# A Perceiver layer on one core: query tiles made inside the cross-attention loop, FFN weights transposed inside the latent-attention steps

## The chip, the cores and the metric

The kernel runs on one core of a Trainium2 chip. The metric is the device time of one execution in microseconds (us), as the median of several runs. Engines are named as in the profile: PE (TensorE matmul), PEld (its weight load), DVE (VectorE), ACT (ScalarE), POOL (GpSimd), SP (SyncE, which only issues transfers here).

## What is computed

The reference takes x (16 batches x 64 tokens x 512), a context (16 x 1601 x 128) and a mask (64 x 1601), and adds three blocks to x, each on a layer-normed x:

```
x = x + xattn(layernorm(x), ctx, ctx, mask)   # 32 query heads, 8 key heads, head size 16, softmax over 1601
x = x + attn(layernorm(x))                    # 128 heads: latent size 64, content size 4, rope part 64
x = x + ffn(layernorm(x))                     # 512 -> 1792 -> 512, gelu; weights and activations rounded
                                              # to fp8 with one scale for each row and 128 columns
```

Tokens are worked on as 8 tiles (PAIRS) of 128 rows, two batches each.

## The kernel before

The program is one stream for each engine, synchronised by semaphores written by hand; every engine works through its own list in order. It has four stages.

**Cross-attention, set-up** (first block of `phase_cross_attention`, L1051 to L1215). x is loaded in four pieces, DVE takes the norm statistics of all 8 tiles, and for each tile t it makes the normalised query, its bf16 rounding and the remainders (L1162 to L1173); ACT repeats them into six "terms" of 16 columns for each head (a product of two float32 numbers as six products of bf16 parts), POOL subtracts the last term from tile 2 on (L1119), PE transposes 32 heads (L1215), and ACT and DVE copy the result out of PSUM (L1187, L1153) into q_stackT, which holds the queries of the whole problem. POOL meanwhile splits the keys of batch 0 into three bf16 parts (`split`, L998 to L1008) and stores them.

**Cross-attention, loop** (second block). A unit is one batch and key head, 128 units in all, each with two halves h of 128 query rows. For a unit PE computes scores (L1345), DVE adds the mask and takes the maximum (`add_max`, L1446, into one of four shift buffers), POOL negates and shifts (`move`, L1258), PE transposes the shifted scores in 7 chunks through a ring of 3 PSUM banks (`turn`, L1366, chunk 3 is the short tail of L1360), ACT exponentiates each chunk (`exp`, L1490), PE multiplies by the values (`pv`, L1380) into the bank opsum, ACT copies that bank (`take`, L1495), PE transposes it back (`back`, L1394), DVE and ACT finish (`output`, `norm`). Even and odd steps differ: in an even step PE runs scores h0, 5 chunks, scores h1, the last 4 chunks, `back`; in an odd one scores h0, 5 chunks, scores h1, and `pv` of two units. Two steps make a pair. POOL also splits the keys of the next batch, in the first four units u of each batch: part 0 after the moves of u=0, parts 1 and 2 after u=1, part 3 after u=2, parts 4 and 5 after u=3; it issues the stores of the parts and the load of the batch after that.

**Latent attention** (`phase_latent_projections`, `phase_latent_attention`). Norm of the 8 tiles, transposes (L345), down, rope-key and up projections (L353, L364, L372); then 64 steps q of two heads each. In a step PE runs rope half 0 (L508), two `back`, transposes of the last step's probabilities (L534), rope half 1, transposes again, scores (L525), values (L544). In the steps from 2 to 58 DVE also rounds one 128x512 piece of the FFN weights in each two steps (`weights`, 9 stages, 28 pieces, result in wdone), SP stores it to a scratch (L448) and loads the first 14 back (L452).

**FFN** (`phase_ffn`). PE transposes the heads and multiplies by wo (L893, L918), transposes the 28 weight pieces through two PSUM banks (L893 with wslots, ACT copies at L874 and L880; 18 pieces before the first tile, 10 after the second), and then for 8 tiles: up (L930), the transposes of the rounded activations, down (L940). DVE adds, normalises and rounds (`quantise_x`, `add_bias`, `quantise_h`, `finish`), ACT has gelu (L858).

## Time and profile before

| | |
|---|---|
| runs | 1911.46, 1911.98, 1912.22 us; median 1911.98 |
| profiled execution | 1911.09 us, span 1909.5 us |
| busy share of the span | PE 95%, DVE 67%, ACT 44%, POOL 35% |
| set-up of cross-attention | 0 to 52.8 us |
| cross-attention loop | 52.8 to 885.9 us |
| projections | 887.9 to 934 us |
| latent attention | 938.0 to 1631 us |
| FFN | 1631.5 us to the end |

The time is that of the run; the span is from the first to the last instruction in its profile, and 1.6 us lie around it. Busy time is no measure of how near PE is to its peak; what counts is whether PE has gaps at a place, and what released it there.

### The profile page before, as it was taken

The numbers are of one execution on the slowest core, as the hardware profiler recorded it, in microseconds if no ns is written. First come the engines' busy times: TensorE is split into PE (matmuls) and PEld (weight loads), VectorE is DVE, ScalarE is ACT, GpSimd is POOL, SyncE is SP. The second block draws the span as 40 slices with busy tenths as digits, with TensorE's granted clock in tenths as the row PEclk, the third lists the DMA queues.
The fourth block names the chain that finished last, engine by engine and source line by source line (L and its number), as shares of the span: only waits on it lengthen the run. The fifth ranks groups of instructions, "written<-read, shape, count | busy, mean of one in ns | idle before, by whom it ended". The sixth has DMA issues, their size and how long they took to land. (4 is left out here: it accounts for less than half of the span.)

```text
span 1909.5 us, 46556 instructions
## 1 busy us (share of the span) xinstructions
PE 1813.8 (95%) x16704; PEld 1155.4 (61%) x16704; DVE 1271.3 (67%) x2122; ACT 849.0 (44%) x1824; POOL 676.2 (35%) x702
## 2 busy tenths in 40 slices
PE   3799999999999999996999999999999999899998
PEld 3577767766766776774365555556565555454553
DVE  8566666666566666664377777777777775479874
ACT  5466666666666666664323233232323233241111
POOL 4677777777777777752000000000000000000000
PEclk9899999999999999998999999999999999999999
DMA  4233434443444444331412121211111110010000
GB/s 149 84 112 116 117 118 118 119 124 116 118 120 120 123 120 122 103 84 40 149 45 68 60 59 55 68 60 51 47 49 51 49 40 21 13 65 6 12 11 17
DMA packets 118316, 148.78 MB, mean 78 GB/s; under 512 B 48064, under 2 KB 80448, under 8 KB 118272
## 3 DMA queue, kind: packets, MB, share of 16 engines
q1 hardware_dynamic: 112128, 115.45, 21.0%
q0 software_dynamic: 6144, 32.79, 4.9%
q8 instruction: 21, 0.34, 0.1%
q14 instruction: 23, 0.19, 0.0%
HBM read 106.50 MB, written 35.40 MB: 74 GB/s over the span
## 5 line engine op out<-in xcount | busy, mean ns | idle before, releaser
L1446 DVE CUSTOM_DVE_ANT_0 shift<-scores,maskrow 128x1601 f32<-128x1601 f32 x256 | 467.7, 1827 | 316.5 <-PE scores L1345 316.5
L1490 ACT ACTIVATE probsT<-tring 128x512 f32<-128x512 f32 (+1 forms) x896 | 444.3, 571 | 152.6 <-PE tring L1366 135.8
L1258 POOL TENSOR_SCALAR shift<-shift,negmax 128x1601 f32<-128x1601 f32 x256 | 410.5, 1607 | 202.2 <-DVE negmax L1446 198.2
L508 PE MATMUL rope_ps<-xT,wslot 128*128 128x512 f32 x1024 | 467.7, 600 | 4.7 <-DMA wslot<-in_wq_rope 4.7
L1366 PE MATMUL tring<-ident,shift 128*128 128x128 f32 x3072 | 393.2, 278 | 10.9 <-POOL shift L1258 8.3
L1366 PEld LDWEIGHTS tring<-ident,shift 128*128 128x128 f32 x3072 | 334.6, 141 | 49.4 <-ACT probsT L1490 14.2
L508 PEld LDWEIGHTS rope_ps<-xT,wslot 128*128 128x128 f32 x1024 | 185.0, 190 | 204.0 <-issue 203.9
L489 POOL COPY vpair<-vnat 64x32 f32 (+1 forms) x256 | 53.0, 207 | 670.2 <-PE out_ps L544 616.9
L1345 PE MATMUL scores<-kslot,qslot 96*128 96x512 bf16 (+1 forms) x1024 | 218.7, 336 | 13.4 <-DVE negmax L1446 7.6
L688 ACT ACTIVATE aprobs<-aprobs 128x512 f32<-128x512 f32 x128 | 80.6, 630 | 258.4 <-DVE aprobs L618 258.4
L1380 PE MATMUL opsum<-probsT,vslot 128*17 128x256 f32 x3072 | 185.6, 380 | 0.6 <-issue 0.6
L608 DVE COPY qb<-rope_ps 64x512 f32<-64x512 f32 x128 | 88.9, 695 | 134.9 <-PE rope_ps L508 133.0
L683 ACT COPY qa<-rope_ps 64x512 f32<-64x512 f32 x128 | 74.0, 578 | 218.5 <-PE rope_ps L508 218.5
L1345 PEld LDWEIGHTS scores<-kslot,qslot 96*128 96x128 bf16 x1024 | 88.1, 97 | 98.2 <-DVE negmax L1446 20.7
L1380 PEld LDWEIGHTS opsum<-probsT,vslot 128*17 128x17 f32 x3072 | 79.6, 97 | 66.4 <-issue 15.8
L930 PE MATMUL up_ps<-w0T,rowT 128*128 128x512 f32 (+1 forms) x256 | 101.3, 542 | 2.7 <-ACT rowT L870 2.7
L1495 ACT COPY outT<-opsum 128x512 f32<-128x512 f32 x64 | 37.5, 585 | 145.7 <-PE opsum L1385 145.7
L940 PE MATMUL down_ps<-w1T,hT 128*128 128x512 f32 x224 | 99.1, 600 | 1.1 <-ACT hT L872 1.1
L618 DVE TENSOR_TENSOR aprobs<-score_ps,rmax 128x512 f32<-128x512 f32 x128 | 88.5, 692 | 5.9
L613 DVE TENSOR_REDUCE rmax<-score_ps 128x8 f32<-128x512 f32 x128 | 87.3, 682 | 5.0 <-PE score_ps L525 5.0
L525 PE MATMUL score_ps<-ka,qa 68*64 68x64 f32 x2048 | 84.7, 225 | 0.0
L534 PEld LDWEIGHTS tr_ps<-ident,aprobs 128*128 128x128 f32 x512 | 61.8, 141 | 34.3 <-issue 33.8
(152 smaller groups left out, 1947.6 us busy)
## 6 DMA issues: line engine op xcount, KB each, us to landing
kparts_scratch<-kpart POOLq DMA_DIRECT2D x48, 400.2 KB, 4.9
kslot<-kparts_scratch SPq DMA_DIRECT2D x128, 150.1 KB
wslot<-in_wq_rope SPq DMA_DIRECT2D x64, 256.0 KB, 2.6
vslot<-in_ctx_v SPq DMA_DIRECT2D x128, 110.5 KB, 2.2
kfull<-in_ctx_kT POOLq DMA_DIRECT2D x16, 800.5 KB, 8.3
kslot<-kparts_scratch SPq DMA_DIRECT2D x128, 100.1 KB
wdeq_scratch<-wdone SPq DMA_DIRECT2D x28, 256.0 KB, 2.0
wslots<-wdeq_scratch SPq DMA_DIRECT2D x28, 256.0 KB, 3.0
```

The costliest lines, as they stand in the source:

```text
L508: last = nc.tensor.matmul(rope_ps[half][:], wslot[s][:, ch, :], xT[:, ch, half * 512:(half + 1) * 512], start=(ch == 0), stop=(ch == DC - 1))
L608: v.tensor_copy(q_rows[1][s][ROPE:, half * 512:(half + 1) * 512], rope_ps[half][ROPE:, :]).then_inc(rope_dve[half], 1)
L613: v.tensor_reduce(rmax[h][:], score_ps[h][:], AX_X, ALU.max).then_inc(max_ready[h], 1)
L618: v.tensor_tensor(probs[h][:], score_ps[h][:], rmax[h][:].rearrange("p (a o) -> p a o", o=1).to_broadcast([P, PAIRS, SEQ]), ALU.subtract). ...
L930: last = nc.tensor.matmul(up_ps[g][:, 0:hi - lo], rowT[:, i % 2, ch, :], w0T[:, ch, lo:hi], start=(ch == 0), stop=(ch == DC - 1))
L940: last = nc.tensor.matmul(down_ps[i % 2][:], hT[:, ch, :], w1T[:, ch, :], start=(ch == 0), stop=(ch == FC - 1))
L1258: g.tensor_scalar(shift[j][:, 0:CTX_LEN], shift[j][:, 0:CTX_LEN], -1.0, negmax[:, j:j + 1], ALU.mult, ALU.add).then_inc(moved, 1)
L1345: last = nc.tensor.matmul(sc_flat[:, lo:hi], qslot[s][:, h, :], kslot[s][:, lo:hi], start=True, stop=True)
L1366: last = nc.tensor.transpose(tring[:, ring_at(k + 1, chunk), q * P:(q + 1) * P], shift[(2 * k + h) % 4][:, at:at + P], ident[:])
L1380: nc.tensor.matmul(opsum[at:at + HD + 1, lo:lo + 2 * P], vslot[s][:, tile, :], pt[:, tile, :], start=(tile < COL_TILES), stop=False)
L1446: v.tensor_tensor_reduce(out=shift[j][:, 0:CTX_LEN], in0=sc_flat[:, 0:CTX_LEN], in1=maskrow[:], scale=-1.0, scalar=3.0e38, op0=ALU.add, op ...
L1490: a.activation(dst, src, ACT.Exp).then_inc(exped, 1)
```

## The change

1. **Set-up.** Only tile 0 is normalised, split into terms and transposed before the loop. x and the keys come in other pieces from SP; the keys of batch 0 are split by ACT (casts) and DVE (subtractions) in halves instead of by POOL. Statistics of the other 7 tiles stay in the set-up, their reciprocal roots move into the loop (`finish_stats`, on DVE after the first unit).
2. **Query tiles in the loop.** The other 7 tiles are 28 tasks of 8 heads each, one in each even step from step 6 to 60. For a task DVE normalises 128x128 two steps ahead (`norm_queries`), ACT writes terms 0 to 2 at the start of the odd step (`first_terms`), POOL subtracts (`rest`) between the unit's two moves, ACT writes terms 3 and 4 (`second_terms`) after that step's five exponentials, POOL the last term (`last_term`) after the second move; in the even step PE makes 8 transposes into the opsum bank between scores h1 and the last four chunks (`turn_queries`), and ACT copies them out (`take_queries`) after chunk 2. The loop of each engine is now two loops, with tasks and without.
3. **Norm statistics.** DVE takes those of tiles 0 to 6 at cross-attention's end, before its last two outputs. The projections begin with tiles 0 to 5, run two of the four 512-wide projections, and only then take tiles 6 and 7. The first two wq_rope slots are loaded there too.
4. **Weights.** A rounded piece is transposed by PE in the latent step after it is ready, four transposes into tr_ps[0], and ACT copies it to its place in SBUF (`turn_piece`, `copy_piece`). The scratch, its stores and loads and the 28 transposing turns of the FFN go.
5. **FFN.** Norms of tiles (0,1), (2 to 5) and (6,7) apart; the projections of tiles 6 and 7 lie between up(0) and up(1); gelu(7) comes ahead of the copies of tile 6; the last tile's down product and output go in two halves of 256 columns.

Its core as a diff:

```diff
+                def subtract(q, half):
+
+                    dve.wait_ge(first_cast, 2 * q + half + 1)
+                    dst = kfull if q == 0 else kpart[2]
+                    cols = k_halves[half]
+                    v.tensor_tensor(dst[:, cols], kfull[:, cols], kpart[q][:, cols],
+                                    ALU.subtract).then_inc(first_rest, 1)
...
+            def finish_stats():
+
+                n = [0]
+
+                def link(ins):
+                    n[0] += 1
+                    ins.then_inc(q_chain, 1)
+                    dve.wait_ge(q_chain, n[0])
+
+                late = slice(1, PAIRS)
+                link(v.reciprocal(rstd[:, late], std[:, late]))
+                link(v.tensor_tensor(newt[:, late], rstd[:, late], rstd[:, late], ALU.mult))
+                link(v.tensor_tensor(newt[:, late], newt[:, late], var[:, late], ALU.mult))
+                link(v.tensor_scalar(newt[:, late], newt[:, late], -0.5, 1.5, ALU.mult, ALU.add))
+                link(v.tensor_tensor(rstd[:, late], rstd[:, late], newt[:, late], ALU.mult))
+                link(v.tensor_scalar(rstd[:, late], rstd[:, late], float(HD) ** -0.5, None, ALU.mult))
+                for dst, src in ((q_mean, mv[:, :, 0:1]), (q_rstd, rstd[:].rearrange("p (t o) -> p t o", o=1))):
+                    v.tensor_copy(dst[:].rearrange("p (t q) -> p t q", q=QUARTERS),
+                                  src.to_broadcast([P, PAIRS, QUARTERS])).then_inc(q_stats, 1)
+
...
+            for i in range(EARLY - 1):
+                turn(i)
+            pe.wait_ge(w_first, 16 * 4)
+            for q in proj_order:
+                if q == 1:
+                    for i in range(EARLY - 1, PAIRS):
+                        turn(i)
+                pe.wait_ge(tr_copied, PAIRS if q % 2 else PAIRS // 2)
...
+            def turn_piece(k, q):
+
+                pe.wait_ge(piece_chain, Q_STAGES * k + Q_STAGES)
+                pe.wait_ge(pt_ready[0], q)
+                for j in range(PIECE):
+                    last = nc.tensor.transpose(tr_ps[0][:, j, :], wdone[:, j * P:(j + 1) * P], ident[:])
+                last.then_inc(piece_turned, 1)
+
...
+                if piece_before is not None:
+                    pe.wait_ge(piece_copied, piece_before + 1)
...
+                if piece is not None:
+                    turn_piece(piece, q)
...
+            def copy_piece(k):
+                act.wait_ge(piece_turned, k + 1)
+                dst = wT[:, bass.ds(k, 1), :].rearrange("p o (c n) -> p (o c) n", c=PIECE)
+                nc.scalar.copy(dst, tr_ps[0][:]).then_inc(piece_copied, 1)
...
+            add_heads(0)
+            add_heads(1)
+            norm(0)
+            quantise_x(0)
+            add_heads(2)
+            add_heads(3)
+            quantise_x(1)
+            add_heads(4)
+            add_heads(5)
+            norm(1)
+            quantise_x(LAG)
             dve.wait_ge(b_in, 32)
             add_bias(0)
-            quantise_x(LAG)
             quantise_h(0)
+            for i in range(EARLY, PAIRS):
+                add_heads(i)
+            add_bias(1)
+            norm(2)
             for i in range(PAIRS):
-                if i + 1 < PAIRS:
...
+            for i in range(EARLY):
+                turn_heads(i)
                 if i >= 1:
                     project(i - 1)
-            project(PAIRS - 1)
-            for k in range(W_FIRST):
-                turn_weights(k)
-            pe.wait_ge(wo_added, PAIRS)
-            for i in range(LAG):
-                turn_x(i)
-                for g in range(len(spans)):
-                    up(i, g)
-            for k in range(W_FIRST, PIECES):
-                turn_weights(k)
+            turn_heads(EARLY)
+            project(EARLY - 1)
+            turn_heads(EARLY + 1)
+            turn_x(0)
+            for g in range(len(spans)):
...
+            def rest(n):
+                pool.wait_ge(q_first, n - QUARTERS + 1)
+                carry_wait(pool, carrier)
+                g.tensor_tensor(rest_h, norm_h, q_terms[:, :, 0, :], ALU.subtract).then_inc(q_rested, 1)
+
+            def last_term(n):
+                pool.wait_ge(q_second, n - QUARTERS + 1)
+                carry_wait(pool, carrier)
+                g.tensor_tensor(q_terms[:, :, 5, :], rest_h, q_terms[:, :, 3, :], ALU.subtract).then_inc(q_ready, 1)
...
+            def batch(b, x_tile=None, parts=True, more=True, tasks=()):
 
                 for u in range(KV_HEADS):
                     n = 2 * KV_HEADS * b + 2 * u
                     move(n, 2 * u % 4)
+                    if u in tasks and u % 2 == 1:
+                        rest(QUARTERS * b + (u + 3) // 2)
                     move(n + 1, (2 * u + 1) % 4)
+                    if u in tasks and u % 2 == 1:
+                        last_term(QUARTERS * b + (u + 3) // 2)
                     for part in ((0,), (1, 2), (3,), (4, 5))[u] if parts and u < 4 else ():
...
+            def turn_queries(n, pair):
+
+                pe.wait_ge(q_ready, n - QUARTERS + 1)
+                if pair is None:
+                    pe.wait_ge(cleared, 1)
+                else:
+                    pe.wait_ge(outT_ready, pair + 1)
+                for h in range(2 * REP):
+                    last = nc.tensor.transpose(q_ps[:, h, :], q_terms[:, h].rearrange("p a d -> p (a d)"), identb[:])
+                last.then_inc(q_turned, 1)
...
+                if task is not None:
+                    turn_queries(task, pair if known(k - 3) else None)
                 if k % 2 == 0 and known(k - 1):
                     turn(i - 1, k - 1, range(TAIL, CHUNKS))
+                if task is not None:
+                    pe.wait_ge(q_evac, task - QUARTERS + 1)
                 if k % 2 == 0 and known(k - 3):
                     back(pair)
...
+            def norm_queries(n):
+
+                wait_count(dve, q_ready, n - QUARTERS)
+                carry_wait(dve, carrier)
+                x_n = X[:].rearrange("p t d -> p (t d)")[:, bass.ds(n * P, P)]
+                v.tensor_scalar(q_norm[:], x_n, q_mean[:, bass.ds(n, 1)], q_rstd[:, bass.ds(n, 1)],
+                                ALU.subtract, ALU.mult).then_inc(q_normed, 1)
...
+            dve.wait_ge(x_added, PAIRS - 1)
+            for t in range(PAIRS - 1):
+                v.bn_stats(bn[:, t, :], X[:, t, :]).then_inc(x_stats, 1)
+            dve.wait_ge(x_stats, PAIRS - 1)
+            for t in range(PAIRS - 1):
+                v.bn_aggr(mv[:, t, :], bn[:, t, :]).then_inc(x_stats, 1)
+            dve.wait_ge(x_stats, 2 * (PAIRS - 1))
+            v.tensor_scalar(var[:, 0:PAIRS - 1], mv[:, 0:PAIRS - 1, 1], EPS, None, ALU.add).then_inc(x_var, 1)
...
+            def take_queries(n):
+                act.wait_ge(q_turned, n - QUARTERS + 1)
+                a.copy(q_stackT[:, bass.ds(n, 1)].rearrange("p o b h s -> p h (o b) s"),
+                       q_ps.rearrange("p h (b s) -> p h b s", b=2)).then_inc(q_evac, 1)
...
+            def first_terms(n):
+                act.wait_ge(q_normed, n - QUARTERS + 1)
+                a.copy(q_terms[:, :, 0:3, :], repeated(norm_h, 3)).then_inc(q_first, 1)
+
+            def second_terms(n):
+                act.wait_ge(q_rested, n - QUARTERS + 1)
+                a.copy(q_terms[:, :, 3:5, :], repeated(rest_h, 2)).then_inc(q_second, 1)
...
-                        for chunk in range(CHUNKS):
+                        for chunk in range(TAIL):
+                            exp(i - 1, k - 1, chunk)
+                    if task is not None:
+                        take_queries(task)
+                    if known(k - 1):
+                        for chunk in range(TAIL, CHUNKS):
                             exp(i - 1, k - 1, chunk)
                 else:
+                    if task is not None:
+                        first_terms(task)
                     if known(k - 1):
                         for chunk in range(5):
                             exp(i - 1, k - 1, chunk)
+                    if task is not None:
+                        second_terms(task)
                     if known(k - 4):
                         norm(pair, (k - 5) // 2 % 3, reused)
 
```

Three places where the instructions move. First PE's even step of the loop with tasks, from scores h1 to `back` (L1345 scores, L1366 and L1360 the transposes of the shifted scores, L1394 `back`; REGISTER_ALU and ISA rows are waits and counters). Before:

```order
L1345 MATMUL scores<-kslot,qslot 128x65
L1355 REGISTER_ALU
L67 REGISTER_ALU
L1360 MATMUL tring<-ident,shift 65x128 x2
L67 REGISTER_ALU
L1366 MATMUL tring<-ident,shift 128x128 x4
L67 REGISTER_ALU
L1366 MATMUL tring<-ident,shift 128x128 x4
L67 REGISTER_ALU
L1366 MATMUL tring<-ident,shift 128x128 x4
L1392 ISA
L1394 MATMUL opsum<-ident,outT 128x128 x4
```

and now:

```order
L1474 MATMUL scores<-kslot,qslot 128x65
L1528 ISA
L1532 REGISTER_ALU
L1534 MATMUL opsum<-identb,q_terms 96x128 x8
L1484 REGISTER_ALU
L69 REGISTER_ALU
L1489 MATMUL tring<-ident,shift 65x128 x2
L69 REGISTER_ALU
L1495 MATMUL tring<-ident,shift 128x128 x4
L69 REGISTER_ALU
L1495 MATMUL tring<-ident,shift 128x128 x4
L69 REGISTER_ALU
```

Eight transposes of q_terms (L1534), with their waits, stand between the scores of h1 and the tail chunk; the three full chunks and `back` follow as before.

Second, ACT's even step (L1682 exponentials, L1687 `take`, L1691 `take_queries`), now, from chunk 0 on:

```order
L1672 ISA
L1682 ACTIVATE probsT<-tring 128x4x128 [waits pv_done,t_ready]
L1672 REGISTER_ALU
L1682 ACTIVATE probsT<-tring 128x4x128 [waits t_ready]
L1672 REGISTER_ALU
L1682 ACTIVATE probsT<-tring 128x4x128 [waits t_ready]
L1691 ISA [waits q_turned]
L1691 COPY q_stackT<-opsum 96x8x2x64
L1672 REGISTER_ALU
L1682 ACTIVATE probsT<-tring 65x256 [waits t_ready]
L1672 REGISTER_ALU
L1682 ACTIVATE probsT<-tring 128x4x128 [waits t_ready]
```

The copy of the queries waits for PE's transposes (q_turned) and stands ahead of the exponentials of the tail chunk (65x256) and of chunks 4 to 6; before, the exponentials followed one another.

Third, PE at the start of the FFN (L893 or L966 transposes, L918 or L987 the product with wo, L930 or L1001 up). Before:

```order
L918 MATMUL up_ps<-wo,rowT 128x512 x8
L893 MATMUL t_ps<-ident,wslots 128x128 x72
L893 MATMUL t_ps<-ident,x_deq 128x128 x4
L930 MATMUL up_ps<-w0T,rowT 128x512 x12
L930 MATMUL up_ps<-w0T,rowT 128x256 x4
L893 MATMUL t_ps<-ident,x_deq 128x128 x4
L930 MATMUL up_ps<-w0T,rowT 128x512 x12
L930 MATMUL up_ps<-w0T,rowT 128x256 x4
L893 MATMUL t_ps<-ident,wslots 128x128 x40
L893 MATMUL t_ps<-ident,x_deq 128x128 x4
L893 MATMUL t_ps<-ident,h_deq 128x128 x4
```

and now:

```order
L966 MATMUL t_ps<-ident,heads_out 128x128 x4
L966 MATMUL t_ps<-ident,x_deq 128x128 x4
L1001 MATMUL up_ps<-wT,rowT 128x512 x8
L966 MATMUL t_ps<-ident,x_deq 128x128 x4
L1001 MATMUL up_ps<-wT,rowT 128x512 x4
L1001 MATMUL up_ps<-wT,rowT 128x256 x4
L987 MATMUL down_ps<-wo,headsT 128x512 x8
L1001 MATMUL up_ps<-wT,rowT 128x512 x12
L1001 MATMUL up_ps<-wT,rowT 128x256 x4
L966 MATMUL t_ps<-ident,x_deq 128x128 x4
L966 MATMUL t_ps<-ident,h_deq 128x128 x4
L1001 MATMUL up_ps<-wT,rowT 128x512 x4
```

The 72 and 40 transposes of wslots are gone, and two products with wo (L987, x8) stand between the up products of tiles 0 and 1.

## Rows read from the trace of the kernel before

**Rows 1.** Windows: length; PE, PEld, DVE, ACT, POOL busy; granted clock, DMA share, GB/s

```profile
80.00:870.00 790.00, 773.92 (x8404) 556.04 (x8396) 485.41 (x617) 512.94 (x1171) 576.71 (x398) 1.00 0.40 115
938.00:1630.00 692.00, 689.74 (x6784) 407.80 (x6784) 507.47 (x1107) 213.88 (x449) 51.37 (x248) 1.00 0.17 53
```

**Rows 2.** Timeline, set-up: start, length, engine, operation, [idle before, releaser]

```profile
4.46 1.29 DVE L1135 BATCH_NORM_STATS2 bn<-X 128x6 f32<-128x512 f32 x2 [4.46 <-DMA X<-in_x]
...
8.94 1.52 POOL L998 CAST kpart<-kfull 128x1601 bf16<-128x1601 f32 x1 [5.58 <-DMA kfull<-in_ctx_kT]
...
13.45 1.32 DVE L1140 TENSOR_SCALAR var<-mv 128x8 f32<-128x8 f32 x1
...
16.86 3.83 DVE L1147 TENSOR_TENSOR rstd<-rstd,newt 128x8 f32<-128x8 f32 x1
17.30 3.36 POOL L1008 TENSOR_TENSOR kpart<-kfull,kpart 128x800 bf16<-128x800 f32 x2
...
20.93 0.55 DVE L1162 TENSOR_SCALAR xq<-X,mv,rstd 128x512 f32<-128x512 f32 x1
...
23.96 6.67 PE L1215 MATMUL qtp<-identb,q_stack 128*96 128x128 bf16 x64 [23.96 <-DVE q_stack L1173]
...
30.96 1.91 ACT L1187 COPY q_stackT<-qtp 96x1024 bf16<-96x1024 bf16 x2
...
32.11 1.96 PE L1215 MATMUL qtp<-identb,q_stack 128*96 128x128 bf16 x32 [1.48 <-ACT q_stackT L1187]
...
52.76 0.85 PE L1345 MATMUL scores<-kslot,qslot 96*128 96x512 bf16 x4 [1.82 <-DVE opsum L1437]
```

**Rows 3.** Timeline of one even step of the loop

```profile
865.74 1.47 PE L1366 MATMUL tring<-ident,shift 128*128 128x128 f32 x12
...
865.94 2.01 ACT L1490 ACTIVATE probsT<-tring 65x256 f32<-65x256 f32 x4 [0.20 <-PE tring L1360]
...
867.05 0.60 PE L1394 MATMUL opsum<-ident,outT 128*128 128x128 f32 x4
...
867.72 0.55 PEld L1345 LDWEIGHTS scores<-kslot,qslot 96*128 96x128 bf16 x4 [0.30 <-DVE negmax L1446]
...
867.85 1.61 POOL L1258 TENSOR_SCALAR shift<-shift,negmax 128x1601 f32<-128x1601 f32 x1 [1.37 <-DVE negmax L1446]
```

**Rows 4.** Timeline of POOL after the fourth unit of a batch

```profile
291.49 3.19 POOL L1258 TENSOR_SCALAR shift<-shift,negmax 128x1601 f32<-128x1601 f32 x2
```

**Rows 5.** Waits in the loop: total, times, longest

```profile
PE tring L1366 <- POOL shift L1258: 8.3, 14, 0.7
```

**Rows 6.** Timeline of PE, projections and first latent step

```profile
896.78 6.47 PE L345 MATMUL proj<-ident,xn 128*128 128x128 f32 x32 [12.51 <-DVE xn L305]
...
903.92 7.13 PE L353 MATMUL proj<-xT,w_down 128*128 128x512 f32 x16 [0.67 <-ACT xT L325]
...
937.97 8.68 PE L508 MATMUL rope_ps<-xT,wslot 128*128 128x512 f32 x16 [4.67 <-DMA wslot<-in_wq_rope]
```

**Rows 7.** Timeline of PE in a latent step

```profile
1203.05 0.60 PE L534 MATMUL tr_ps<-ident,aprobs 128*128 128x128 f32 x4
```

**Rows 8.** Timeline, first product with wo read by DVE

```profile
1639.08 0.69 DVE L830 TENSOR_TENSOR X<-X,up_ps 128x512 f32<-128x512 f32 x1 [7.88 <-PE up_ps L918]
```

**Rows 9.** Timeline, FFN tiles 0 and 1

```profile
1714.83 3.70 PE L930 MATMUL up_ps<-w0T,rowT 128*128 128x512 f32 x8 [0.18 <-ACT rowT L870]
...
1721.57 2.02 DVE L130 TENSOR_REDUCE qscalet<-h_bf 128x14 f32<-128x1792 bf16 x1
...
1735.60 2.22 DVE L813 TENSOR_TENSOR h_act<-up_ps,b 128x512 f32<-128x512 f32 x4
```

**Rows 10.** Timeline, end of the FFN

```profile
1873.81 1.70 ACT L858 ACTIVATE h_bf<-h_act 128x1792 bf16<-128x1792 f32 x1
...
1876.94 13.69 PE L940 MATMUL down_ps<-w1T,hT 128*128 128x512 f32 x28 [0.46 <-ACT hT L872]
...
1893.35 12.28 PE L940 MATMUL down_ps<-w1T,hT 128*128 128x512 f32 x28 [0.68 <-ACT hT L872]
```

More of the change, by code:

```diff
@@ L339, in _, with turn @@
         def _(pe):
-            for i in range(PAIRS):
+            def turn(i):
                 pe.wait_ge(xn_ready, i + 1)
@@ L712, in step @@
                     rope_copy(q, s, 1)
+                if piece is not None:
+                    copy_piece(piece)
             step(0, 0, first=True)
             step(1, 1, second=True)
-            with act.Fori(2, NPAIR - 1, 2) as q:
+            for q in range(2, TURN_AT):
+                step(q, q % 2)
+            with act.Fori(0, PIECES) as k:
+                for s in range(2):
+                    step(PIECE_STEPS * k + TURN_AT + s, s, piece=None if s else k)
+            with act.Fori(TURN_AT + PIECE_STEPS * PIECES, NPAIR - 1, 2) as q:
                 for s in range(2):
@@ new lines, in evac @@
+                def evac(q):
+                    act.wait_ge(tr_ready, q + 1)
+                    nc.scalar.copy(q_stackT[:, q].rearrange("p b h s -> p h b s"),
+                                   qtp[q][:].rearrange("p h (b s) -> p h b s", b=2)).then_inc(ev_act, 1)
+                act.wait_ge(var_ready, 1)
+                nc.scalar.activation(std[:, 0:1], var[:, 0:1], ACT.Sqrt).then_inc(std_ready, 1)
+                for q in range(2):
+                    for half in range(2):
+                        cast(q, half)
@@ L1322, in step @@
                     load_x(b // 2 - 1)
+            for j in range(1, SLOTS):
+                load(sp, 0, j, j, True)
             for i in range(SLOTS, NI):
@@ new lines, in norm_queries @@
+            def norm_queries(n):
[4 more added lines that the diff above has]
+                                ALU.subtract, ALU.mult).then_inc(q_normed, 1)
+            head = FIRST_STEPS - 3
+            for i in range(head):
+                step(i, i, (i - 5) // 2, task=task_at(i + 2))
+                if i == 0:
+                    finish_stats()
+                    dve.wait_ge(q_stats, 2)
@@ new lines, in _ @@
+            for loops in (range(TASK_LOOPS), range(TASK_LOOPS, (NI - FIRST_STEPS) // STEP_UNITS)):
+                with dve.Fori(loops.start, loops.stop) as m:
+                    for k in range(head, head + STEP_UNITS):
+                        task = task_at(k + 2) if loops.start == 0 else None
+                        step(STEP_UNITS * m + k, k, STEP_UNITS // 2 * m + (k - 5) // 2,
+                             task=None if task is None else 3 * m + task)
+            for i in range(NI - 3, NI):
```

617 lines of the change are left out of this document (327 added, 290 removed).

## The prediction

> **What bounds the kernel now.** I read the windows first, then the timeline at each place that the change touches. The windows [rows 1] show PE at 98% of the loop (773.9 of 790 us), and at 99.7% of the latent steps, with a granted clock of 1.00 (the 2.4 GHz level), while no other engine is over 74%. So there work added to PE costs its length, and work taken off others gives nothing. The set-up is different: the first scores start at 52.76, behind eight tiles in which PE works 1.96 us and idles 1.48 [rows 2]. The start of the FFN is a chain of PE, DVE and ACT [rows 8, 9], its end one of ACT and PE [rows 10]. About 0.2% of the time (3.8 us) is the least that I take a measurement to tell from no change.
>
> **Set-up: -30.0.** What the loop needs is tile 0 and the keys of batch 0. The first 512 KB of x are there at 4.46 and 800 KB of keys at 8.94 [rows 2]; with 256 KB asked for first I take 3.7. One tile's statistics (0.65, half of 1.29 [rows 2]), the root and some eight small steps of 0.2 us give 6.3. Tile 0's chain from its first step at 20.93 to PE's first transpose at 23.96 is 3.0 [rows 2]; DVE now has four key subtractions of 800 columns among its steps, 1.05 each by the 0.69 that 512 columns take [rows 8]: 13.7 with 0.2 for gaps. PE then transposes 32 heads: 1.96 us at the later pace, 3.3 at the pace of its first two tiles (6.67 for 64 [rows 2]), so 17.2; ACT and DVE copy out at 0.96 each (1.91 for two [rows 2]), DVE between seven statistics of 0.65: 18.1. The query load ends near 20.5, DVE's last statistics near 21.6, with the root and the block's end 22.3, the first scores 22.8. 52.8 - 22.8 = 30.0; the end could be at 20 if only the keys and queries counted and at 28 if the load of slot 1, now issued after the block's start, holds unit 1: 25 to 33.
>
> **Start of the loop: +2.5.** `finish_stats` puts six small DVE steps and two copies between the maxima of unit 0 and unit 1. By length they are 1.6 us in a gap of 1.8. But two rows show small DVE steps held by POOL: L1140 took 1.32 us and L1147 3.83 where the steps around them take 0.2, and L1147 ended at 20.69 with POOL's two subtractions (17.30 + 3.36 = 20.66) [rows 2]. POOL shifts and casts here. Between 0 and 3.8 I take 2.5.
>
> **The 28 query tasks: +24.9.** Row by row in the even step [rows 3]: PE starts the three full chunks at 865.74 and `back` at 867.05, 0.44 a chunk; then PE waits 0.30 for DVE's maximum at 867.72. The eight transposes cost 8/32 x 1.96 = 0.49 [rows 2]. ACT can take the queries 0.2 later, at 866.19, for 0.96; only then comes the exponential of the tail chunk (0.3 of the 2.01 for four [rows 3]), at 867.5, and chunk 6 needs the bank of the tail chunk: PE, ready at 867.10, waits 0.45. `Back` ends at 868.43 instead of 867.5, and 0.22 of that was waiting for DVE before. So 0.71 a task, 28 x 0.71 = 19.9. Casts of ACT (0.47, 0.37) and DVE's normalising (0.3) fall into gaps of over 1 us.
>
> POOL is the second part. After the key parts of the first four units it is behind: the shifts of the fifth start back to back [rows 4], and PE waits for them 14 times by up to 0.7 [rows 5], once a batch. The change puts four subtractions of about 0.35 into that stretch, against 2 x 0.71 that PE is later: 0.5 more in each of 7 batches, 3.5. `second_terms` waits for `rest`, and behind it in ACT stand `norm`, `take` and the exponentials of the next even step; in the units where POOL is late that is 0.4 late at most, some 1.5 in all. Together 5. The bounds: 28 x 0.49 = 13.7 (all but the transposes hidden), and below under the second rival.
>
> **Projections: -7.2.** Now PE starts at 896.78, needs 6.47 for 8 tiles and goes on at 903.92 with 7.13 for two projections and as much for two more, to 918 [rows 6]. With the statistics of tiles 0 to 6 done in DVE's gap at the end of the loop, PE starts near 889.5 (block start 887.9, five steps of 0.2, one normalisation), has six tiles at 894.4, two projections at 901.4, the last two tiles with their copies at 903.6, two projections at 910.7. 4 to 9.
>
> **First latent step: -3.0.** PE waited 4.67 us for wslot [rows 6]; the block change and the clearing of out_ps keep about 1.6 of it. The slow first matmuls (8.68 for 16 where the projections took 7.13 [rows 6]) I leave as they are; 0 to 4.5.
>
> **Pieces in the latent steps: +12.9.** Four transposes more in 28 of 64 steps. Four such took 0.60 with their fill [rows 7]; at the pace of the loop's chunks (865.74 to 867.05 for 12 [rows 3]) 0.44. I take 0.46: 28 x 0.46. Nothing is hidden, as PE has no gap there [rows 1]. The wait for tr_ps[0] is met 3 us ahead, the piece itself was rounded a step before, ACT's copy of 0.6 falls into gaps, DVE's next stage 9 is two steps away; the 28 stores and 14 loads that go were behind PE. 12 to 17.
>
> **FFN start: -18.1.** Up(2) begins at 1714.83 [rows 9], 83.3 us after PE's first FFN instruction at 1631.5. Counted anew from there: the first product with wo reaches DVE at +7.55 [rows 8], five more at 3.87 each (4 matmuls of 0.86 and a turn) to +26.9, a turn, turn x(0) and its copy to +28.5, up(0) and turn x(1) to +41.0. DVE then sets the pace: add_bias to +43.1 (2.22 [rows 9] begun before), gelu 1.7 [rows 10], `quantise_h` 14.03 (1735.60 - 1721.57 [rows 9]) to +58.9, two added tiles 2.9, add_bias(1) 2.2, norm and root 0.6 to +64.6, ACT's copy of x(2) to +65.2. PE has projected tiles 6 and 7 and up(1) by +60.2 and waits 4. 83.3 - 65.2 = 18.1. By PE's work alone it would be 22; with table loads of ACT (root, gelu) in line 15. From there on I take PE's pitch as it is, which DVE follows with some us to spare.
>
> **End: -3.1.** gelu(7) stood between the copies of tile 6 (1873.81, 1.70 [rows 10]): 1.3; the down product after it took 13.69 where the last took 12.28 [rows 10]: 1.4; halves save 0.9 in the last tile; DVE is then 0.5 late. 1 to 4.
>
> **Sum.** -30.0 + 2.5 + 19.9 + 5.0 - 7.2 - 3.0 + 12.9 - 18.1 - 3.1 = -21.0. The profiled execution took 1911.09: 1890.1. The median of the runs shown is 0.9 above it, so I say 1890.
>
> **A rule against it.** L1147 stayed until POOL's second operation was over [rows 2]. Of this the Trainium skill says (SBUF — State Buffer, Who interferes with whom) that VectorE and GpSimd share a port pair, that whichever starts first holds it for its whole instruction, and that tensor_scalar and two-input VectorE instructions can need it. By that rule a normalisation that comes second would wait for one POOL operation and not for two; the trace has the longer wait.
>
> **The rivals.**
> - *DVE's normalisation is locked out (slower).* `norm_queries` is due right behind the maximum at 867.66, and the shift that the same maximum releases starts at 867.85 [rows 3]. If POOL gets in first, or is behind anyway, DVE waits until POOL pauses, as at L1147 [rows 2], and the maximum of the next unit, due 1 us later, is late; PE needs it for the next scores. Per batch: after u=0 3.1 us of POOL (shift and cast) cost PE 1.6, after u=2 1.5, after u=4 (the two shifts and more [rows 4]) 2.5, after u=6 0.1: 5.7 x 7 = 40 in place of the 5. 1890 + 35 = 1925. It decides from a loss of 46 us in the loop, 1.6 a task. Against it: where POOL was idle DVE is 0.2 ahead. 9%.
> - *Locked out only where POOL is behind.* 1.5 + 2.0 for u=2 and u=4, less the 1.2 that POOL then catches up, 7 times: 16 for 5, so 1901. 15%.
> - *ACT's ring has slack.* The copy of the queries doesn't hold chunk 6, POOL's extra work hides, `finish_stats` too: 28 x 0.49 = 13.7: 1890 - 6.2 - 5 - 2.5 = 1876. 14%.
> - *The FFN does not follow.* If the root of tiles 6 and 7, in front of the copies of x(2) and h(0), or DVE holds PE again after up(2), the 18 and 3 shrink to about 4: 1907. For it: `quantise_h` alone is 14.0 us of a tile [rows 9]. 4%.
>
> The forecast has 58% (its own range 1882 to 1898). Leaving out the slower rival and a little at each end, the range is 1876 to 1907. Faster by over 0.2%: 0.88; within 0.2%: 0.03, what lies between the rivals; slower: 0.09.
>
> **What would show it.** First scores at 22 to 24 us; a PE pair in the loop 0.7 longer with tasks than without, with a wait of chunk 6 on the exponential of the tail; L1638 at 0.3 us (near 1.6 or 3 it is the first rival); latent steps of 10.7 and 11.2 in turn; up(2) 65 us after the FFN's first transposes. A loop with tasks longer by 46 us or more, or first scores later than 35, would make it wrong.

## The result, and the profile after

The changed kernel took 1898.83 us (median of 4 runs, 1895.34 to 1901.55), the kernel before 1912.05 (4 runs): ratio 0.9932, 95% interval 0.9919 to 0.9944. It is 13 us faster, inside the range and 9 us short of the forecast. The profiled execution took 1900.15, its span is 1898.6 where the one before has 1909.5.

| part | before | after | measured | forecast |
|---|---|---|---|---|
| first scores start | 52.76 | 28.23 | -24.5 | -30.0 |
| first scores to first `back` | 34.04 | 37.14 | +3.1 | +2.5 |
| first `back` to the 63rd of 64 | 791.87 | 819.13 | +27.3 | +24.9 |
| projections, block start to first `lat` product | 29.95 | 25.12 | -4.8 | -7.2 |
| first `lat` product to first rope matmul | 20.12 | 17.24 | -2.9 | -3.0 |
| first rope matmul to first of the FFN | 693.56 | 704.63 | +11.1 | +12.9 |
| FFN's first to up(2) | 83.3 | 63.4 | -19.9 | -18.1 |
| up(2)'s first 8 matmuls | 3.70 | 6.43 | +2.7 | 0 |
| start of down(5) to the end | 48.8 | 45.9 | -2.9 | -3.1 |

These add up to -10.8; the spans differ by 10.9. From the 63rd `back` to the next block it is 9.2 in both, and from the end of up(2)'s first 8 matmuls to down(5) 142.1 in both.

**Set-up.** Timeline of the changed kernel; it answers to [rows 2]:

```profile
12.03 0.33 SPq L1178 DMA_DIRECT2D kparts_scratch<-kpart  x1
...
12.70 3.62 PE L1305 MATMUL qtp<-identb,q_stack 128*96 128x128 bf16 x32 [12.70 <-DVE q_stack L1258]
...
19.04 4.05 SPq L1111 DMA_DIRECT2D kslot<-kparts_scratch  x3
...
20.27 0.21 ACT L1296 ACTIVATE std<-var 128x7 f32<-128x7 f32 x1 [3.76 <-DVE var L1266]
23.22 0.62 SPq L1121 DMA_DIRECT2D qslot<-q_stackT  x1
...
24.50 1.28 ACT L1682 ACT_TABLE_LOAD   x1 [4.01 <-PEq L1142]
...
28.23 1.52 PE L1474 MATMUL scores<-kslot,qslot 96*128 96x512 bf16 x4 [11.90 <-DMA qslot<-q_stackT]
...
30.01 1.83 DVE L1591 CUSTOM_DVE_ANT_0 shift<-scores,maskrow 128x1601 f32<-128x1601 f32 x1 [4.76 <-PE scores L1474]
```

The engines did what I had worked out (transposes at 12.70, forecast 13.7; last root 20.27, forecast 22.3). SyncE did not: its row loads wait for the stores of the key parts, and the table of transfers of the first 12 us shows why (KB each, median us to landing):

```profile
X<-in_x SPq DMA_DIRECT2D x1, 1024.0 KB, 11.3
maskrow<-in_mask SPq DMA_DIRECT2D x2, 400.2 KB, 12.7
kparts_scratch<-kpart SPq DMA_DIRECT2D x2, 400.2 KB, 11.2
```

The first store, asked for at 8.01, is in at 19.03, and the first row load goes out at 19.04.

**Loop.** Two rows of `back` before, then three after (the 28th pair with a task ends at 450.95):

```profile
86.80 0.60 PE L1394 MATMUL opsum<-ident,outT 128*128 128x128 f32 x4
...
878.67 0.60 PE L1394 MATMUL opsum<-ident,outT 128*128 128x128 f32 x4
```

```profile
65.37 0.60 PE L1523 MATMUL opsum<-ident,outT 128*128 128x128 f32 x4
...
450.95 0.60 PE L1523 MATMUL opsum<-ident,outT 128*128 128x128 f32 x4
...
884.50 0.60 PE L1523 MATMUL opsum<-ident,outT 128*128 128x128 f32 x4
```

From one `back` to the next it is 12.60 before (13.44 in most pairs of u=4, every fourth), 13.40 to 13.49 with a task (13.76 to 15.30 at u=4), and without tasks 12.60 to 12.69 again (13.0 to 13.5 at u=4). The ordinary pair, timeline after, against [rows 3]:

```profile
256.37 0.39 PE L1489 MATMUL tring<-ident,shift 128*65 128x128 f32 x2
256.59 1.04 PE L1495 MATMUL tring<-ident,shift 128*128 128x128 f32 x8
256.67 1.01 ACT L1691 COPY q_stackT<-opsum 96x1024 bf16 x1 [0.51 <-PE opsum L1534]
257.57 1.83 ACT L1682 ACTIVATE probsT<-tring 65x256 f32<-65x256 f32 x4
...
257.99 0.34 DVE L1638 TENSOR_SCALAR q_norm<-X,q_mean,q_rstd 128x128 f32 x1
258.01 0.66 PE L1495 MATMUL tring<-ident,shift 128*128 128x128 f32 x4 [0.38 <-ACT probsT L1682]
```

PE waits 0.38 us ahead of the last four transposes, for the exponential of the tail, and that stood behind the copy of 1.01: the forecast's mechanism. The pair of u=4 is another matter:

```profile
284.39 0.60 POOL L1093 DMA_DIRECT2D kparts_scratch<-kpart  x1 [0.66 <-POOL kpart L1088]
...
284.79 3.52 DVE L1638 TENSOR_SCALAR q_norm<-X,q_mean,q_rstd 128x128 f32 x1
...
285.03 3.19 POOL L1365 TENSOR_SCALAR shift<-shift,negmax 128x1601 f32<-128x1601 f32 x2
...
288.34 0.51 ACT L1703 CAST q_terms<-q_norm 128x384 bf16<-128x384 f32 x1 [2.13 <-DVE q_norm L1638]
...
289.40 0.43 PE L1489 MATMUL tring<-ident,shift 128*65 128x128 f32 x2 [1.10 <-ACT probsT L1682]
```

DVE's 0.34 us operation comes while POOL issues a store, and stays until both late shifts are over (285.03 + 3.19 = 288.22). ACT's cast waits for it, ACT's exponentials stand behind the cast, and PE waits 1.10. The seven operations of u=4 took 2.74, 3.14, 0.35, 3.50, 3.52, 3.50 and 3.14 us, the seven of u=2 0.58 to 0.60 and the others 0.34 or 0.35. POOL's issue of a transfer is not what decides. The operations of 65.96 and 120.45 came within the first of the two shifts (65.43 and 120.31) and stayed through both as well. The one of 175.42 came during an issue (175.00 to 175.59) and 0.22 us ahead of the shift, as the one of 284.79 did with 0.24, and was not held:

```profile
120.45 3.14 DVE L1638 TENSOR_SCALAR q_norm<-X,q_mean,q_rstd 128x128 f32 x1
...
175.42 0.35 DVE L1638 TENSOR_SCALAR q_norm<-X,q_mean,q_rstd 128x128 f32 x1
```

**FFN.** Timeline and windows (PE's granted clock is the number ahead of the last two) of the changed kernel:

```profile
1703.34 0.20 ACT L928 ACTIVATE std<-var 128x2 f32<-128x2 f32 x1 [18.28 <-DVE var L185]
1703.45 0.57 ACT L948 COPY rowT<-t_ps 128x512 f32<-128x512 f32 x1
...
1704.07 6.43 PE L1001 MATMUL up_ps<-wT,rowT 128*128 128x512 f32 x8 [3.57 <-ACT rowT L948]
```

```profile
1700.50:1704.00 3.50, 0.00 (x0) 0.00 (x0) 3.09 (x11) 0.66 (x3) 0.00 (x0) 0.83 0.00 0
1704.00:1710.50 6.50, 6.43 (x10) 2.81 (x11) 6.05 (x15) 3.48 (x4) 0.00 (x0) 0.57 0.00 0
```

The wait ahead of up(2) was forecast (4 us); that the eight matmuls behind it run at about the 1.2 GHz level was not. Before, 0.18 us of idle stood there and they took 3.70 [rows 9].

### The profile page after: what moved, and what is told of

Same layout as the page of the kernel before. It is cut to its first block and busy times, and to the rows that moved or that the text cites. A ratio compares the mean times of both kernels' runs of the same rounds, so it can differ in the third digit from the quotient of the medians.

```text
span 1898.6 us, 46891 instructions
## 1 busy us (share of the span) xinstructions
PE 1813.5 (96%) x16732; PEld 1161.4 (61%) x16732; DVE 1279.8 (67%) x2140; ACT 877.6 (46%) x1881; POOL 682.0 (36%) x742
## 5 line engine op out<-in xcount | busy, mean ns | idle before, releaser
L1682 ACT ACTIVATE probsT<-tring 128x512 f32<-128x512 f32 (+1 forms) x896 | 441.2, 570 | 124.5 <-PE tring L1495 114.9
L1495 PE MATMUL tring<-ident,shift 128*128 128x128 f32 x3072 | 400.5, 279 | 18.4 <-ACT probsT L1682 10.7
L1474 PE MATMUL scores<-kslot,qslot 96*128 96x512 bf16 (+1 forms) x1024 | 219.5, 337 | 22.2 <-DMA qslot<-q_stackT 11.9
L1001 PE MATMUL up_ps<-wT,rowT 128*128 128x512 f32 (+1 forms) x256 | 104.1, 554 | 5.5 <-ACT rowT L948 5.5
L1013 PE MATMUL down_ps<-wT,hT 128*128 128x512 f32 (+1 forms) x252 | 97.7, 546 | 1.4 <-ACT hT L948 1.4
L542 PE MATMUL score_ps<-kb,qb 128*64 128x64 f32 x2048 | 81.5, 222 | 0.0
```

The lines of the kernel that those rows point to most:

```text
L542: last = nc.tensor.matmul(score_ps[h][rows, b // 2, :], q_rows[h][s][:, tok], k_rows[h][s][:, tok], start=True, stop=True)
L1001: last = nc.tensor.matmul(up_ps[g][:, 0:hi - lo], rowT[:, i % 2, ch, :], wT[:, lo // P:hi // P, ch * P:(ch + 1) * P], start=(ch == 0), sto ...
L1013: last = nc.tensor.matmul(down_ps[(i + k) % 2][:, cols], hT[:, ch, :], w1T[:, ch, cols.start // P:cols.stop // P, :], start=(ch == 0), sto ...
L1474: last = nc.tensor.matmul(sc_flat[:, lo:hi], qslot[s][:, h, :], kslot[s][:, lo:hi], start=True, stop=True)
L1495: last = nc.tensor.transpose(tring[:, ring_at(k + 1, chunk), q * P:(q + 1) * P], shift[(2 * k + h) % 4][:, at:at + P], ident[:])
L1682: a.activation(dst, src, ACT.Exp).then_inc(exped, 1)
```

## The experiments

Times are medians; the kernel before took 1911.1 to 1911.6 beside them. The theory to be tried: a query task costs its transposes (0.49), the wait that ACT's copy makes (0.4), and once a batch the lock of DVE; the set-up is held by transfers; the FFN by one root. Rival for the loop: POOL's or ACT's load as a whole. The four runs of the changed kernel lie 6 us apart, so a difference of 2 to 4 us between its median and another says little by itself; what an edit did is read from the traces, one for each kernel.

**1. `norm_on_act`.** DVE's operation goes to ACT:

```
-                if task is not None:
-                    norm_queries(task)
...
+                a.activation(q_norm[:], x_n, ACT.Identity, bias=q_mean[:, bass.ds(n, 1)],
+                             scale=q_rstd[:, bass.ds(n, 1)]).then_inc(q_normed, 1)
```

> The changed kernel with DVE's normalising of the queries done by ACT (one activation with scale and bias) in front of its first cast; two more small DVE steps at the start. Theory (DVE's small operation is held by POOL's back-to-back shifts once a batch, 3.52 us at u=4): the pair of u=4 goes from 15.05 to about 13.5 and the run loses 7 x 1.6 = 11 us, less some 1 us for ACT's 0.3 us more a task: 1888. The spread from run to run shrinks if the lock makes it. Rival (the long pair comes from POOL's own lateness with the four subtractions more): the pair stays at 14.5 to 15, at most 3 us gained.

1894.98 us, 0.9912 (0.9899 to 0.9926). Two small steps are added to `finish_stats` as well. The pairs of u=4 take 13.4 to 13.9, where six of the seven took 14.7 to 15.3 (the seventh, 13.76, is the one whose operation took 0.35), and first to last `back` 811.34 us for 819.13: 7.8 us less, 7.6 of it at u=4. POOL's lateness is still there; in the pair whose operation took 3.52, PE now waits 0.20 for it:

```profile
281.69 3.19 POOL L1365 TENSOR_SCALAR shift<-shift,negmax 128x1601 f32<-128x1601 f32 x2
282.77 0.49 ACT L1697 ACTIVATE q_norm<-X,q_mean,q_rstd 128x128 f32 x1
...
283.43 1.52 PE L1495 MATMUL tring<-ident,shift 128*128 128x128 f32 x12 [0.20 <-POOL shift L1365]
```

So most of the long pair was the lock. I expected 11 because I counted seven pairs at 1.6; one was not locked, and the other six gained 1.2 to 1.4 each. The first `back` comes 1.6 us later after the first scores than in the changed kernel (38.7 for 37.1): ACT waits there for the statistics ahead of its first exponential. These two come to 6.2, and the two spans differ by 6.5; the medians differ by 3.9 only, and which runs hold the rest is open.

**2. `take_after_tail`.** ACT's order, even step:

```
-                    if task is not None:
-                        take_queries(task)
...
+                        exp(i - 1, k - 1, TAIL)
+                    if task is not None:
+                        take_queries(task)
```

> The changed kernel with ACT's copy of the turned queries one exponential later, behind that of the tail chunk. Theory (chunk 6 of PE waits 0.4 us for the tail's exponential because the copy stands ahead of it): that wait goes, some of it comes back ahead of PE's turning back of the output, which waits for the copy; 0.3 us a task less, 28 times: 1890. Rival (ACT as a whole sets the pace in that stretch, so the order within it is nothing): 1899, the wait only moves.

1892.06 us, 0.99 (0.9885 to 0.9915). The pair goes from 13.40 to 13.08, which is 12.60 and the transposes' 0.48; all of the wait is gone. First to 63rd `back` is 812.02, 7.1 less, and 6.8 of that lies in the 21 pairs outside u=4; at u=4, where five of the seven operations of DVE were locked (2.73 to 3.70), the seven pairs together gained 0.7.

```profile
266.33 1.47 PE L1495 MATMUL tring<-ident,shift 128*128 128x128 f32 x12
266.53 0.38 ACT L1682 ACTIVATE probsT<-tring 65x256 f32<-65x256 f32 x1 [0.64 <-PE tring L1489]
266.81 1.00 ACT L1691 COPY q_stackT<-opsum 96x1024 bf16 x1
```

**3. `no_tasks_in_loop`** returns nothing from `task_at` and loads the queries of tile 0 throughout; those of the other seven tiles are left out.

> The changed kernel without its 28 query tasks in the loop; the queries of the first four are used throughout, so the later queries are left out of the computation. By the trace the tasks cost 27.3 us in the loop: 1871.5. If the loop in which nothing is added is longer than in the kernel before for another reason (loads with four dimensions, the changed start), less comes off: near 1876 for each 4.5 us of it.

1870.67 us. First to last `back` is 792.30 (before 791.87), so nothing in the loop but the tasks costs; from first scores to first `back` it is 35.66, against 34.04 before and 37.14 in the changed kernel: `finish_stats` costs 1.6. The other 1.5 is not the tasks', for 7 and 9 below, which have them, take 35.76. It lies in PE's pace: twenty transposes that start at 45.76 took 4.51 us in the changed kernel (granted clock 0.52 from 45 to 51 us), where they took 3.29 here (0.83) and 4.00 in 9 (0.72).

**4 and 5. The two halves of the change alone.** `new_attention_only` is the old kernel with the changed cross-attention (without the statistics at its end), `old_attention_new_rest` the reverse.

> The kernel before with the changed set-up and loop alone; weights, projections and the start of the FFN stay as before. By the two traces: set-up -24.5, start of the loop +3.1, tasks +27.3: 1912 + 5.9 = 1918, so this half of the change loses. If the loss in the loop depends on anything of the other half, or the gains are shared, it comes out elsewhere; under 1908 would contradict the stage sums.

> The set-up and loop of the kernel before with the other half of the change: statistics at the end of the loop, projections, weights turned in the latent steps, start and end of the FFN. By the two traces: projections -4.8, first latent step -4.4, pieces +12.6, FFN start -19.9 and 2.8 back, end -2.6: 1912 - 16.3 = 1895.7, so this half alone is faster than the whole change by 3. By the difference of the whole and of its first half alone (1898.8 - 1916.6) it is 1894.

1916.56 us, 1.0026 (1.0015 to 1.0037), and 1892.89 us, 0.9906 (0.989 to 0.9923). The first half loses 5 us, the second alone is 6 us faster than the whole change, and what they give separately adds up to the whole: 5.0 - 18.2 = -13.2.

**6. `root_behind_turns`.** ACT's root of tiles 6 and 7 moves behind the copy of h(0), and DVE's `add_bias(1)` ahead of `add_heads(6)`:

```
-                    root(2)
+                if (kind, i, g) == ("h", 0, 0):
+                    root(2)
```

> The changed kernel with the root of tiles 6 and 7 behind the copy of the first turned h of tile 0 in ACT's order (it stands ahead of the copy of x(2)), and the bias of tile 1 ahead of adding heads 6 and 7 in DVE's. Theory (PE idles 3.57 us for that copy, and the granted clock of 0.57 in the 6.5 us behind the idle costs 2.8 more): up(2) starts right behind its transposes, 3.4 us earlier, and its 8 matmuls take 3.7 instead of 6.43: 6 us less, 1893. Rival (the clock falls there whatever PE did before): 3.4 less. Rival (DVE then holds PE at the next h): the time stays.

1893.41 us, 0.9902 (0.9885 to 0.9918): 5.4 less. Up(2) starts 3.5 us earlier after the FFN's first transposes (59.9 for 63.4), and its eight matmuls take 3.70 for 6.43. The 3.5 is the edit's; that the clock's 2.7 is too holds for these two traces, as in 2 and 3 the same eight took 3.70 behind 3.6 us of idle.

```profile
1699.13 0.58 ACT L948 COPY rowT<-t_ps 128x512 f32<-128x512 f32 x1 [16.32 <-PE t_ps L967]
...
1699.77 3.70 PE L1002 MATMUL up_ps<-wT,rowT 128*128 128x512 f32 x8 [0.24 <-ACT rowT L948]
```

**7. `masks_late`.** The mask loads go behind the row loads, and POOL waits for the three stores before it asks for the next context.

> The changed kernel with the mask rows asked for behind the rows of the first keys, and the context of batch 1 only when the key parts of batch 0 are stored. Theory (the stores of the key parts take 11 us to land because 2.6 MB of x, masks and the next context share the queues with them, and the load of the first slot waits for them at 19.04): the stores land some 4 to 6 us earlier, the first scores start near 24 to 25 in place of 27.3 to 28.2, and the run loses 3 to 4 us: 1895. Rival (DVE's statistics and the block's end, 20.3, with the load of the queries hold it): the first scores move by under 1.5 us.

1901.02 us, 0.9953 (0.9936 to 0.9969): no gain, and the medians are 2 us above the changed kernel. The first half of the theory held (the stores land in 4.1 us), the second did not. POOL, SyncE and the loop's first operation:

```profile
16.51 0.73 POOL L1096 DMA_DIRECT2D kfull<-in_ctx_kT  x1 [14.43 <-DMA kparts_scratch<-kpart]
...
17.96 0.58 SPq L1121 DMA_DIRECT2D qslot<-q_stackT  x1
...
29.26 1.28 ACT L1684 ACT_TABLE_LOAD   x1 [8.19 <-PEq L1142]
```

No engine has work after 21.1, and yet the block ends at 29.2, when POOL's transfer (12.4 us to landing, so 28.9) is in. The second mask load landed at 30.5, after the block's end, so it was not that one.

**8. `four_edits`** joins 1, 2, 6 and 7.

> All four edits together: normalising on ACT, the copy behind the tail's exponential, masks and context late, root behind the turns. If they are independent: 1898.8 - 3.9 - 6.8 - 3.5 - 6 = 1878.6. If ACT with the normalising and the later copy collide in the odd step, up to 5 us of it are lost: 1884.

1891.53 us, 0.9902 (0.9886 to 0.9919): 13 us above the sum that I expected, and 6.5 above the sum of what the four gave one by one (7 lost 2.2). The pair is 13.46, not 13.08. ACT's odd step:

```profile
243.64 0.51 ACT L1700 ACTIVATE q_norm<-X,q_mean,q_rstd 128x128 f32 x1
244.17 0.51 ACT L1703 CAST q_terms<-q_norm 128x384 bf16<-128x384 f32 x1
244.59 1.56 ACT L1678 ACTIVATE probsT<-tring 128x512 f32<-128x512 f32 x3
245.24 0.43 PE L1492 MATMUL tring<-ident,shift 128*65 128x128 f32 x2 [0.20 <-ACT probsT L1678]
```

The copy that 2 moved back and the normalising that 1 put in front of the exponentials meet in ACT, and PE waits for it again: 0.36 on average in the 21 pairs outside u=4, 7.6 us in all against 2; the pairs of u=4 take 13.5 to 14.1, as in 1. The set-up of 7 gave nothing here either. Each edit alone had slack that the two together use up.

**9. `context_by_sync`** is 7 with the context of batch 1 asked for by SyncE (its own semaphore) in place of POOL.

> As the kernel with late masks, but the context of batch 1 is asked for by SyncE, behind the load of the first queries, in place of GpSimd. Theory (in the kernel with late masks the set-up's block ended at 29.26, when GpSimd's own transfer, issued at 16.51, had landed, though every engine had no work left after 21.1; GpSimd's end of block waits for its transfers): the loop's block starts at 21.5 and the first scores near 23, 5 us earlier than in the changed kernel; 1894 to 1895. Rival (an end of block waits for any transfer under way, the masks too, which landed at 28 to 29): it starts at 27 or later again and the run takes 1899 or more.

1901.11 us, 0.9939 (0.9924 to 0.9954). The block now ends at 21.4, so POOL's own transfer had held it; but the first scores start at 28.18:

```profile
16.62 1.18 SPq L1200 DMA_DIRECT2D maskrow<-in_mask  x2
...
17.93 0.58 SPq L1125 DMA_DIRECT2D qslot<-q_stackT  x1
...
21.46 1.28 ACT L1685 ACT_TABLE_LOAD   x1 [0.27 <-PEq L1146]
...
28.18 1.51 PE L1477 MATMUL scores<-kslot,qslot 96*128 96x512 bf16 x4 [11.15 <-DMA qslot<-q_stackT]
```

The queries, asked for at 17.93, lie behind 800 KB of masks.

**10. `queries_before_masks`** is 9 with the queries asked for first.

> As the kernel in which SyncE asks for the context, with the load of the first queries ahead of the two loads of the masks (800 KB), where it stood behind them and took 10 us to land. Theory (what bounds the set-up once the block's end is free is what lies ahead in the transfer queues): the queries land near 21 and the first scores start at 22 in place of 28.2; the first maximum starts when the masks are there, near 26 in place of 29.96: 3 to 4 us in all, 1895. Rival (the bytes as a whole bound it, in whatever order): the masks land as late as the queries did, the first maximum starts at 28 to 30, the time stays at 1899 to 1901.

1899.19 us, 0.9937 (0.9923 to 0.995). The first scores start at 23.12, and now the first maximum waits:

```profile
23.12 1.51 PE L1477 MATMUL scores<-kslot,qslot 96*128 96x512 bf16 x4 [6.61 <-DMA qslot<-q_stackT]
...
27.93 1.83 DVE L1594 CUSTOM_DVE_ANT_0 shift<-scores,maskrow 128x1601 f32<-128x1601 f32 x1 [6.23 <-DMA maskrow<-in_mask]
```

The first maximum starts at 30.01, 32.48, 29.96 and 27.93 in the changed kernel, 7, 9 and 10. That and the 1899.19 lie nearer to the rival. In the first 32 us 6.9 MB pass in the changed kernel and 6.8 MB in 10; in 7, 9 and 10 a different transfer is the last that the loop waits for. The profiled run of 10 took 1893.25, its other four 1896.1 to 1901.1; I can't say from one trace what those spent.

**11 and 12. `all_repairs`, `all_repairs_two`.** Edits 2, 6 and 9, ACT's normalising one pair ahead (behind the scaling of the output, where ACT idles), and POOL's clearings in the projections behind the first six normalisations; the second with the order of loads of 10.

> The changed kernel with: the context by SyncE and late masks; ACT's copy behind the tail's exponential; the normalising on ACT, but one pair ahead, behind the scaling of the output, where ACT idles 0.9 us, in place of in front of the first cast, where it cost the tail chunk 0.38 us a pair in the run of four edits; the root behind the turns; GpSimd's clearings in the projections behind the first six normalisations. Theory: pairs with a task at 13.08 (12.60 and the transposes' 0.48), 13.8 at most at u=4: 9.0 and 7 us less in the loop; 5 in the set-up if the theory of the run beside this holds; 6 in the FFN; 1 in the projections: 1898.8 - 28 = 1871. If the early normalising still collides, the pair is 13.4 and the run 1880.

> The kernel with all repairs and the same order of the loads: 3 to 4 us below its 1879.9, so 1876, or 1880 if the bytes as a whole bound the set-up. The first 16 matmuls of the first latent step take 7.1 or 10.2 us by the clock that they get after the same idle time, so 3 us of spread from run to run stay.

1879.92 us, 0.9834 (0.9821 to 0.9848), and 1878.36 us, 0.9829 (0.9815 to 0.9842): the fastest, 20 us below the changed kernel. In 11 the pairs are 13.07 to 13.32, 13.4 to 13.9 at u=4, and first to last `back` 805.74 (13.4 less than in the changed kernel); the projections take 22.4 for 25.1 (and for 23.8 in 9, see below). The 9 us that 11 misses its sum by are about the 5 of the set-up, which 9 denies, and in the profiled run, which is 2 above the median, 3 in the loop and 3 of clock in the first latent step (below).

## Why the prediction was right and where it missed

- **Set-up (forecast -30.0, measured -24.5): the step that failed.** It added up what the engines do, took 3 us for the loads behind it and let the block end with DVE. The engines kept to it within 2 us. What bounds the stretch is the transfers and the order in which they wait for one another: the stores took 11 us to land, and after each reordering another transfer ended last (7, 9, 10). It is not their bytes alone: up to 21 us the DMA engines were 94 to 99% busy (some 308 GB/s), but from 22 to 24 us they moved 19 to 37 GB/s, while SyncE's row loads waited for the stores and the queries, asked for at 23.22, stood behind the row loads. Asking for less ahead of the stores (7) moved the query load to 17.96; no run here has the queries ahead of the row loads. The forecast's upper end, 28.0 with the load of slot 1 as its reason, had the right kind of cause, and the result lies just past it.
- **Start of the loop (+2.5, +3.1).** `finish_stats` was held as [rows 2] let expect: L1625 and L1626 took 1.46 and 1.45 while POOL shifted and cast, 1.6 us in all (3), which is less than the 2.5. The other 1.5 is PE's granted clock (3), which the forecast doesn't have: that the sum came near is luck.
- **Query tasks (+24.9, +27.3).** The mechanism was right and is shown piece by piece: 0.48 for the transposes (2), 0.32 for the wait that the copy makes, 0.80 a pair where I had 0.71: PE's wait was 0.38 for 0.45, and less of DVE's 0.22 came off it. The 21 pairs outside u=4 cost 17.2 us (14.9 by the forecast's 0.71), the seven of u=4 10.4, and the pairs without tasks 0.3 less than before.
- **The 5 us for POOL's part: near in size by luck, wrong in mechanism.** The tasks cost 27.3, and 28 x 0.80 = 22.4, which leaves 4.9. I gave 5 to POOL being late, and 15% to a DVE that is locked out where POOL is behind. That second rival is what happened, at u=4 alone: six of the seven operations were locked, and taking them off DVE gave 7.6 us back there (1). What is left of the seven pairs' 10.4 is 2.8, less than the 5.6 of 0.80 each: where PE waited for POOL anyway (13.44 for 12.60 before), half of a task's cost seems to hide. It was not the 16 of the rival: at u=2 the operation took 0.6 at most, and at u=4 a lock cost 1.2 to 1.4. The first rival did not come: where POOL was idle, DVE was ahead of it, as the forecast had it.
- **The rule on the shared port.** L1625 and L1626 each ended with the one POOL operation under way, as the Trainium skill says (SBUF — State Buffer, Who interferes with whom: VectorE and GpSimd exclude each other from a shared port pair for whole instructions). At L1638 the trace does not agree: six times DVE stayed through two shifts, 2.74 to 3.52 us, once it came as near and was not held (0.35), and at u=2, 0.5 us ahead of a shift's end with the next right behind, it ended with the first (0.58). Here the longer wait, taken from L1147 [rows 2], was the better guide. L1147 too came while POOL issued a store (16.71, 0.57 us) and stayed through the two subtractions behind it. The prediction says that the steps around it took 0.2; L1144 took 1.14 and ended with POOL's cast, one operation. What decides between one and two is open.
- **Projections (-7.2, -4.8).** I left out POOL's clearings: L311 took 1.38 and 1.76 us for two tiles beside them, and in 11, where they come later, 1.00. The stretch is 2.7 us shorter there, 1.3 of it by the clearings and the rest by the clock: 9, which has the clearings where the changed kernel has them, takes 23.8, with 3.60 for the first eight products (granted clock 1.00) where the changed kernel has 4.54 (0.78).
- **First latent step (-3.0, -2.9) and pieces (+12.9, +11.1).** Most steps are 10.79 and 11.14 in turn, 21.93 for two where it was 21.48: 28 x 0.45 = 12.6, as worked out. The rest down to 11.1 is the first 16 rope matmuls, 7.13 us for 8.68 [rows 6]: a matter of the granted clock (8.83 in 7 and 8), and luck.
- **FFN start (-18.1, -19.9 and 2.7 back) and end (-3.1, -2.9).** Worked out from DVE's chain and close. The idle of PE was foreseen; its price in clock was not, and the step "from there on I take PE's pitch as it is" missed 2.7 us in this trace (none in those of 2 and 3).

## What to carry to other kernels

Cost an edit in a tuned loop by what it puts in front of the ring that feeds the busiest engine, not by its length: the copy cost 0.32 us by its place, and cost nothing one instruction later. In a set-up, add up the bytes asked for ahead of each load, follow which load waits for which store, and look at what the block's end waits for, before adding up the engines' steps. Try each half of a change alone: here one half lost 5 us and hid behind the other's 18.

## What the runs showed of the hardware

- A short DVE operation next to two back-to-back shifts of POOL took 2.74 to 3.52 us instead of 0.34, six times of seven: it came within the first shift or up to 0.24 us ahead of it. The seventh came 0.22 us ahead and took 0.35, so how near it comes does not settle it.
- The end of a block waited for a transfer that POOL had asked for (block start 29.26), and not for the same one asked for by SyncE (21.46), which landed 11.9 us after its issue.
- The granted clock after a short idle differs from run to run. Behind 3.56 to 3.59 us of idle ahead of up(2), the eight matmuls took 3.70 (2, 3), 5.40 (5, 7, 10), 6.43 (the changed kernel), 6.74 (9) and 6.77 (1); behind 0.24 us always 3.70 (6, 8, 11, 12). Behind 2.24 to 2.28 us ahead of the first latent step, the sixteen took 7.13 (2, 6), 8.83 (7, 8, 12) and 10.18 or 10.19 (9, 11). The windows of 11 there show the 1.2 GHz level for 6 us:

```profile
920.50:922.50 2.00, 2.00 (x3) 0.97 (x4) 0.00 (x0) 0.00 (x0) 1.33 (x7) 0.50 0.15 41
922.50:924.50 2.00, 2.00 (x4) 0.86 (x3) 0.00 (x0) 0.00 (x0) 0.00 (x0) 0.50 0.27 51
924.50:926.50 2.00, 2.00 (x3) 0.67 (x2) 0.00 (x0) 0.00 (x0) 0.00 (x0) 0.50 0.98 360
926.50:930.70 4.20, 4.20 (x12) 1.65 (x12) 0.69 (x1) 0.58 (x1) 0.00 (x0) 0.98 0.74 268
```

- The changed kernel and 10 spread over 6 and 8 us from run to run, 5 over 0.8. The clock above can make 3 us at each of two places, and 1.5 at the start of the loop. The four kernels in which ACT normalises (1, 8, 11, 12) spread over 2.3 to 4.6, the six with the changed loop and L1638 on DVE besides the changed kernel (2, 4, 6, 7, 9, 10) over 3.7 to 7.9. That fits a lock that does not come in every run, and doesn't show it, as only one run of each kernel has a trace.
